# Weighted expert rows: from one VectorE operation in SBUF to ScalarE, a PSUM bank and a VectorE addition

**Profiler page.** The page is one execution under the profiler, slowest core; times in us unless marked ns, Lnnn a source line. Parts: engine busy times, 40 slices in busy tenths (PEclk is TensorE's granted clock), DMA queues, the critical chain, the costliest instruction groups (busy, mean ns, idle before and its releaser), DMA issues. The chain is left out here.

```text
span 2568.9 us, 27931 instructions
## 1 busy us (share of the span) xinstructions
PE 1852.4 (72%) x8792; PEld 908.7 (35%) x8792; DVE 1882.0 (73%) x1463; ACT 1313.2 (51%) x2458; POOL 1875.4 (73%) x1018
## 2 busy tenths in 40 slices
PE   6766767677676443999995657676776767449997
PEld 2112222222222222888882111222222222116665
DVE  4999999999999962000035999999999999991222
ACT  5756667575666511222233565665756667442221
POOL 3999999999999927870004989999999999980000
PEclk9887978889797666999997868787787978669999
DMA  6664544635455235876534443536354544612000
GB/s 176 169 156 108 129 101 102 150 91 132 105 116 133 64 97 188 300 267 202 185 118 119 97 119 89 134 75 161 83 128 102 125 124 95 135 41 78 33 33 25
DMA packets 193376, 313.89 MB, mean 122 GB/s; under 512 B 32081, under 2 KB 83665, under 8 KB 190946
## 3 DMA queue, kind: packets, MB, share of 16 engines
q1 hardware_dynamic: 187010, 285.09, 43.3%
q0 software_dynamic: 6240, 27.27, 2.9%
HBM read 251.99 MB, written 56.10 MB: 120 GB/s over the span
## 5 line engine op out<-in xcount | busy, mean ns | idle before, releaser
L579 POOL TENSOR_TENSOR dbu<-du_rep,rows_bc 128x1024 f32<-128x1024 f32 x512 | 1193.5, 2358 | 96.4 <-DVE du_rep L1452 44.6
L1398 DVE TENSOR_TENSOR_SCAN ring<-ring,dbu 128x1024 f32<-128x1024 f32 x384 | 876.4, 2282 | 19.4 <-ACT ring L825 18.6
L825 ACT ACTIVATE ring<-delta_rep,a_neg 128x512 f32<-128x512 f32 (+1 forms) x1024 | 658.3, 674 | 0.8
L1408 DVE TENSOR_TENSOR prod<-ring,rows_bc 128x1024 f32<-128x1024 f32 x384 | 470.2, 1224 | 13.2
L1161 PE MATMUL y<-prod,stack 128*32 128x512 f32 x2048 | 333.1, 782 | 124.0 <-POOL prod L591 99.2
L823 ACT ACTIVATE ring<-zero_col 128x1 f32<-128x1 f32 x512 | 87.5, 171 | 588.8 <-DVE prod L1408 537.1
L591 POOL TENSOR_TENSOR prod<-dbu,rows_bc 128x1024 f32<-128x1024 f32 x128 | 301.7, 2357 | 22.7 <-DVE dbu L1398 22.6
L1398 DVE TENSOR_TENSOR_SCAN dbu<-ring,dbu 128x1024 f32<-128x1024 f32 x128 | 291.9, 2280 | 33.0 <-ACT ring L825 30.0
L1157 PE MATMUL y<-u,skip 32*32 32x512 f32 x512 | 106.2, 913 | 239.8 <-DVE prod L1408 208.0
L1601 DVE TENSOR_TENSOR yt<-pj,b 128x512 f32<-128x512 f32 x23 | 15.9, 692 | 329.2 <-PE pj L1291 329.2
L1089 PE MATMUL pj<-xs,taps 32*32 32x509 f32 (+3 forms) x1792 | 201.3, 591 | 9.3 <-ACT xs L757 9.3
(11 more groups left out here) (198 smaller groups left out, 2569.1 us busy)
## 6 DMA issues: line engine op xcount, KB each, us to landing
delta_rep<-chunk_scratch SPq DMA_DIRECT2D x248, 256.0 KB, 4.5
du_rep<-chunk_scratch SPq DMA_DIRECT2D x248, 256.0 KB, 7.5
w<-in_W SPq DMA_DIRECT2D x46, 1024.0 KB, 5.6
rows_bc<-xdbl_scratch SPq DMA_DIRECT2D x256, 128.0 KB, 3.1
chunk_scratch<-delta SPq DMA_DIRECT2D x62, 256.0 KB, 2.1
chunk_scratch<-du SPq DMA_DIRECT2D x62, 256.0 KB, 2.4
bf_w<-in_up_w POOLq DMA_DIRECT2D x7, 1024.0 KB, 8.6
bf_w<-in_down_w POOLq DMA_DIRECT2D x7, 1024.0 KB, 7.3
```

What stands on the lines that cost most here:

```text
L579: nc.gpsimd.tensor_tensor(out=dbu[:, t % DBU, :, :], in0=du_rep[:, c % 2, i:i + 1, :].broadcast_to([P, 2, L]), in1=rows_bc[:, 0, 2 * j:2 * ...
L825: a = nc.scalar.activation(ring[:, s % 2, i, i:L], delta_rep[:, c % 2, q, i:L], ACT.Exp, scale=a_neg[:, c, q, 2 * j + i:2 * j + i + 1])
L1398: nc.vector.tensor_tensor_scan(out=term if by_pool(t) else decay, data0=decay, data1=term, initial=0.0, op0=ALU.mult, op1=ALU.add).then_in ...
L1408: nc.vector.tensor_tensor(out=prod[:, s % PRODS, :, :], in0=ring[:, s % 2, :, :], in1=rows_bc[:, 1, 2 * j:2 * j + 2, :], op=ALU.mult).then ...
```

**Starting point.**

| what | before |
|---|---|
| median of 3 runs, us | 2571.01 |
| the profiled execution's own time, us | 2571.03 |
| its span in the trace, us | 2568.9 |
| VectorE busy, us (share) | 1882.0 (73%) |
| GpSimd busy, us (share) | 1875.4 (73%) |
| TensorE busy, us (share) | 1852.4 (72%) |
| ScalarE busy, us (share) | 1313.2 (51%) |
| granted TensorE clock, mean | 0.839 |
| first additions of expert rows in sequences 1, 2, 3 of the second layer, start, us | 1578.0, 1696.5, 1813.7 |
| statistics of the block in sequences 4, 5, 6, 7 of that layer, start, us | 1860.8, 1969.7, 2079.0, 2187.9 |

**Reference program.**

```python
x = layernorm(x + mamba0(x))        # state space, 512 channels, 16 states
x = layernorm(x + experts(x))       # top 1 of 8 experts
x = layernorm(x + mamba1(x))
x = layernorm(x + butterfly_ffn(x))

def mamba(x):                       # cut
    xs, z = split(x @ in_proj.T)
    u  = silu(causal_conv(xs))
    dt, Bv, Cv = split(u @ x_proj.T)
    delta = softplus(dt @ dt_proj.T + b)
    h[t] = exp(delta[t] * A) * h[t-1] + delta[t] * Bv[t] * u[t]
    y[t] = (h[t] * Cv[t]).sum(states) + u[t] * D
    return (y * silu(z)) @ out_proj.T

def experts(x):                     # cut
    p = softmax(x @ Wg + bg)
    return p.max() * mlp[p.argmax()](x)
```

**Modification.** ScalarE now weights the gathered rows, two of the four token tiles at a time, into bank 1 of `y` at its steps 5 and 7; VectorE adds the bank to x with one operation for the two tiles, at its steps 5 and 7, and takes the statistics after the second. The bank holds nothing at that point: sequence b's channel group 1 starts later, and group 3 of the sequence before has been read at step 3. GpSimd issues the gather for the next of these sequences at its step 13, the first one ahead of the layer, and makes the scale at step 16. The first four expert norms, ahead of the layer, keep the old form (`add_expert`).

```diff
-        DVE_AT = dict(gate=(18, 20, 27, 3), res=(23, 25), stats=26, expert=15)
-        POOL_AT = dict(delta=(28, 1, 8, 15), norm=31, gather=5, expert=21)
-        ACT_AT["expert"] = 24
+        DVE_AT = dict(gate=(18, 20, 27, 3), res=(23, 25), stats=26, expert=(5, 7))
+        POOL_AT = dict(delta=(28, 1, 8, 15), norm=31, gather=13, expert=16)
+        ACT_AT["expert"], ACT_AT["weigh"] = 24, (5, 7)
...
                         if lay and b + EARLY < B:
-                            if s == POOL_AT["gather"]:
-                                gather(b + EARLY)
+                            if s == POOL_AT["gather"] and b + EARLY < B - 1:
+                                gather(b + EARLY + 1)
...
                 for e in range(EARLY):
                     gather(e)
                     norm_power(norm_no("expert", 0, e))
+                gather(EARLY)
 
             def gather(e):
 
-                ge(pool, gathered_added, e)
+                ge(pool, gathered_added, min(e, EARLY))
+                ge(pool, y_weighed, 2 * max(e - EARLY, 0))
...
+            def weigh(e, p):
+
+                act.wait_ge(gathered, 16 * TT * (e + 1))
+                act.wait_ge(y_free, C * (B + e - EARLY))
+                if e == EARLY:
+                    act.wait_ge(du_copied, 2 * Q)
+                if p:
+                    act.wait_ge(y_added, 2 * (e - EARLY) + 1)
+                for i in (2 * p, 2 * p + 1):
+                    t = e * TT + i
+                    a = nc.scalar.activation(y[:, 1, i % 2 * D:(i % 2 + 1) * D], yg[:, i, :], ACT.Copy,
+                                             scale=w_top[:, t:t + 1])
+                a.then_inc(y_weighed, 1)
...
+                        for p in range(2):
+                            if lay and s == ACT_AT["weigh"][p] and b + EARLY < B:
+                                weigh(b + EARLY, p)
...
                     ge(pe, y_free, C * g + c - 1)
+                    if c == 1 and B <= g < 2 * B - EARLY:
+                        pe.wait_ge(y_added, 2 * (g - B + 1))
...
-                        if lay and s == DVE_AT["expert"] and b + EARLY < B:
-                            add_expert(b + EARLY)
+                        for p in range(2):
+                            if lay and s == DVE_AT["expert"][p] and b + EARLY < B:
+                                add_weighed(b + EARLY, p)
+                        if lay and s == DVE_AT["expert"][1] and b + EARLY < B:
+                            dve.wait_ge(y_added, 2 * (b + 1))
                             dve.wait_ge(norm_done, norm_no("expert", 0, b + EARLY))
                             norm_stats(b + EARLY, norm_no("expert", 0, b + EARLY))
...
+            def add_weighed(e, p):
+
+                dve.wait_ge(y_weighed, 2 * (e - EARLY) + p + 1)
+                r = rows(e, 2 * p, 2).rearrange("p n d -> p (n d)")
+                nc.vector.tensor_tensor(out=r, in0=y[:, 1, :], in1=r, op=ALU.add).then_inc(y_added, 1)
```

More of the change, by code:

```diff
@@ L220, in build @@
         gathered_added = sem("gathered_added")
+        y_weighed, y_added = sem("y_weighed"), sem("y_added")
         xg_loaded = [sem("xg_loaded0"), sem("xg_loaded1")]
```

**After the run.** Run time stayed within half a per cent, down by 0.47%.

| what | before | after |
|---|---|---|
| median, us | 2567.12 (5 runs, 2565.39 to 2572.83) | 2555.99 (5 runs, 2555.29 to 2559.0) |
| ratio after to before | | 0.9953, 95% interval 0.9939 to 0.9968 |
| the profiled execution's own time, its span, us | 2571.03, 2568.9 | 2559.0, 2557.3 |
| VectorE busy, us | 1882.0 | 1851.1 |
| GpSimd busy, us | 1875.4 | 1873.3 |

The account below looks back on a forecast made before the run. GpSimd was taken to bound the four sequences once VectorE was relieved: about 2.8 us saved in each of three and 7.7 in the fourth, sum 16, taken as 17 us. Predicted 2,554 us, within 2,546 to 2,563; faster 0.90.

Parts of the forecast that it names:

- VectorE loses 8.1 us a sequence: First four sequences of the second state-space layer: 9.5 us of VectorE operations removed, 1.4 us of PSUM additions added; 32 us in all.
- ScalarE has slack: In those four sequences ScalarE gets four copies of about 0.55 us, at steps where it has slack.
- the two half-steps through one bank: Slower case, chance 0.04: weigh, add, weigh, add delays ScalarE's decays; scans wait, some 2.5 us more than the gain at each point.
- GpSimd becomes the limit: In the four sequences with expert rows GpSimd, still issuing gathers and expert statistics, sets the pace, so 32 us isn't expected.
- 2.8 us saved in each of three sequences: Sequences still issuing a gather: GpSimd's 110.03 us, gaps of about 0.9 and 4.3 idle make 115.2 of 118.0 us.
- 7.7 us saved in the fourth: Fourth sequence with expert rows: it issues no gather, so 115.2 less 4.9, 110.3 us are needed.
- The gather ahead of the layer is free: The gather moved before the second state-space layer falls into 7.57 us of GpSimd's idle time and costs nothing.
- a sum of 16: Whole forecast gain in us: about 2.8 in each of three sequences and 7.7 in the fourth.
- some idle time closing up: Allowance in the four sequences for idle time that may close up, raising the forecast gain from 16 to 17 us.

**Why the prediction was right in its direction and size, and which terms missed.**

The main cause of the gain: in each of four sequences of the second state-space layer, VectorE's four additions of expert rows read two SBUF tensors and stood in a row, so that each waited for a whole GpSimd product. They took 2,319 ns each in the layer, and four of them 1.67 us ahead of it, where GpSimd was idle. With the same four operations one per step, and nothing given to ScalarE or PSUM, they took 1,186 ns, the kernel 0.997 of the time before, and the layer 7.5 us less; with two additions of rows that ScalarE had weighted, still in SBUF, it was 1,300 ns, 0.9954 and 11.2 us; with the PSUM bank 673 ns, 0.9953 and 15.4 us, or 0.9939 and 16.3 us with the gather at another step. So most of the gain comes from fewer operations that take turns with GpSimd, and not in a row; how much the bank adds isn't settled, as the times with and without it overlap.

All these kernels also issue one gather less inside the layer. With that, and the four operations in a row at an earlier step, the kernel took 1.0046 of the time before, so the new schedule alone carries no gain. No run moves the gather alone, so its share of the gain stays open.

The Trainium skill, in "SBUF — State Buffer", section "Who interferes with whom", says that a VectorE instruction with two SBUF inputs contends with a GpSimd instruction that reads SBUF, and that one with at most one SBUF input doesn't, outside the modes that use both ports. The traces agree: from SBUF the addition took 0.68 to 2.83 us, and where it was held up it ended about 0.55 us after a GpSimd product did; from PSUM it took 0.67 to 0.68; statistics with one SBUF input took 0.41 us in the same place.

Point by point, as predicted:

- VectorE loses 8.1 us a sequence. Right: 9.5 us became 1.35, and its busy time fell by 8.0 us in a stretch of one sequence.
- ScalarE has slack and the two half-steps through one bank make no scan late enough to cost the gain. Right: the changed sequences got shorter, 118.5 to 114.2 us and 116.4 to 111.9, and in the first of these stretches VectorE waited for ScalarE from 1696 us on, but not around its two additions at 1661 and 1669 us.
- GpSimd becomes the limit and leaves about half of the VectorE time unused. Right for sequences with a gather: 4.0 us of more VectorE work in each cost 0.2 us in the first two together and 1.6 in the third, and without the gathers they shortened by 7.9 and 2.3 us. The path was not in the forecast: VectorE waited 6.2 us for ScalarE's decays in a sequence with a gather and 4.0 without, none of it directly for GpSimd.
- 2.8 us saved in each of three sequences, from GpSimd's work, its gaps and the idle time of a sequence without expert rows. Too low: 6.2 us in the stretch with the first two and 4.3 us in the third. GpSimd idled less than assumed (114.2 less 109.62, less the gather's gaps of 0.9, is 3.7 us, against 4.3) and worked 0.4 us less; 114.2 us were measured where 115.2 were reckoned.
- 7.7 us saved in the fourth, which loses its gather. This step failed: it took GpSimd for the limit there too, at 110.3 us. 4.5 us were saved, and 111.9 us measured. The 1.6 us above 110.3 are half of the shortfall of 3.2; the other half is that this sequence had taken 116.4 us before, and not the 118.0 that the forecast counted from. VectorE sets the 111.9, with 107.0 us of work and 4.0 us of waits for ScalarE's decays: 4.0 us more of its work cost 3.9 us there, and this stretch and the one before it both took 111.9 us once the gathers were left out. It is about the 108.9 us of a sequence without expert rows plus the two additions, 1.35 us, and the statistics of the expert rows, 1.8 us.
- The gather ahead of the layer is free. Right: GpSimd still idled 1.97 us after it.

The two misses nearly cancel, which is luck: 15.4 us in the layer against a sum of 16, and 17 with some idle time closing up. Over the whole kernel 12 us were measured, 8 to 16 by the interval. Between the profiles 12 us show, since the changed kernel's profiled execution began the layer 4.3 us later, within the 1404 to 1409 us over all traces.

**What to carry to other kernels.**

Where VectorE and GpSimd run side by side, don't cost a VectorE operation with two SBUF tensors by its own length: here one took 0.42 us with GpSimd idle, 2.3 us, a GpSimd product's length, in a row beside it, and 1.19 us on average when it stood apart. Look first whether such operations stand in a row: here the same operations, with the gather moved to the same later step, gave 0.3% when they were spread over four steps and cost 0.46% when they stood in a row at one. Then ask of each stretch apart which engine limits it once the stall is gone: here two engines were within 3 us of each other, one the limit in sequences with a gather and the other without.

**What the runs showed of the hardware that was not expected.**

Turn-taking depends on when the VectorE operation comes: the same addition took 0.68 us when it came as a product ended and 2.83 us when it came 0.07 us after one began, and the following GpSimd product grew from 2.36 to between 2.76 and 2.80 us. In a row, even short operations (1.67 us for four with GpSimd idle) are stretched to a GpSimd product each, 2.3 to 2.4 us.
